# Writing out every batch of two attention stages in place of the engines' loops

### What is the reference?

```python
h = take(table, x)                                  # (8, 1024, 192)
h = h + attn(layernorm(h), Wq, Wk, Wv, Wo)          # causal softmax attention, 12 heads
x = layernorm(h)
qkv = x @ W1_w + W1_b                               # channel attention:
w = softmax(q(16 x N) @ k(N x 16) / sqrt(N))        # a 16 x 16 matrix for each head
a = (w @ v).reshape(B, N, D) @ W2_w + W2_b
x = layernorm_global(a + x, ln1_w, ln1_b)           # one mean and variance of the whole tensor
gate = softmax(mean(x @ r_w + r_b, over N)); vals, idx = top_k(gate, 2)
m = sum over the two chosen experts of vals * (gelu(x @ fc_w[e] + fc_b[e]) @ proj_w[e] + proj_b[e])
h = h + layernorm_global(m + x, ln2_w, ln2_b)
```

### Which lines change?

The loops go. `stretches` lists every batch (and every pair of the channel stage) by itself, with the counts that all batches before it have made, and `Numbers` gives plain integers, so that all waits are on constants and all addresses are fixed. The list of batch 0, of the middle batches and of the last one stay what they were; the expert stage is not touched.

```diff
 def stretches(head, parts):
-    out, start, first = [], dict(head.count), 0
+    out, start = [], dict(head.count)
     for order, times in parts:
-        out.append((times if times > 1 else None, first, order, dict(start)))
-        first += times
-        for kind, n in order.count.items():
-            start[kind] = start.get(kind, 0) + n * times
+        for _ in range(times):
+            out.append((len(out), order, dict(start)))
+            for kind, n in order.count.items():
+                start[kind] = start.get(kind, 0) + n
     return out
...
 class Numbers:
-    def __init__(self, start, per, loop, eng=None):
-        self.start, self.per, self.loop, self.eng, self.held = start, per, loop, eng, {}
+    def __init__(self, start):
+        self.start = start
     def __call__(self, kind, what, each=1, more=0):
-        fixed = each * (self.start.get(kind, 0) + what["before"].get(kind, 0)) + more
-        per = each * self.per.get(kind, 0)
-        if not per or isinstance(self.loop, int):
-            return fixed
-        if per not in self.held:
-            self.held[per] = self.eng.snap(self.loop * per)
-        return self.held[per] + fixed
+        return each * (self.start.get(kind, 0) + what["before"].get(kind, 0)) + more
...
         def run_batches(eng, work, parts):
-            for batches, first, order, start in parts:
-                if batches:
-                    with eng.Fori(0, batches) as b:
-                        work(order, Numbers(start, order.count, b, eng), b + first if first else b)
-                else:
-                    work(order, Numbers(start, {}, 0), first)
+            for b, order, start in parts:
+                work(order, Numbers(start), b)
```

More of the change, by code:

```diff
@@ L337, in run_stretches @@
         def run_stretches(eng, work, head, parts):
-            work(head, Numbers({}, {}, 0), 0)
+            work(head, Numbers({}), 0)
             run_batches(eng, work, parts)
         def run_batches(eng, work, parts):
-            for batches, first, order, start in parts:
-                if batches:
-                    with eng.Fori(0, batches) as b:
-                        work(order, Numbers(start, order.count, b, eng), b + first if first else b)
-                else:
-                    work(order, Numbers(start, {}, 0), first)
+            for b, order, start in parts:
+                work(order, Numbers(start), b)
         def wait(eng, sem, value):
@@ L543, in work @@
                                                pattern=[[0, GROUP], [1, P]], channel_multiplier=-1).then_inc(masked, 1)
-                            if order is STRETCHES[0][2]:
+                            if order is STRETCHES[0][1]:
                                 each = (B - 2) * TT // (G * TT)
@@ L548, in work @@
                                 gather(range(at, at + each))
-                    if order is STRETCHES[0][2]:
+                    if order is STRETCHES[0][1]:
                         land(range(2, B))
                 land([0])
-                work(HEAD, Numbers({}, {}, 0), 0)
+                work(HEAD, Numbers({}), 0)
                 gather(range(TT, 2 * TT))
```

### What did one profiled run look like?

How to read it: one execution, slowest core, us unless ns; L and a number is a source line. 1 busy time by engine, 2 the same in 40 slices (tenths; PEclk the granted TensorE clock), 3 DMA queues, 4 the chain that set the end, 5 groups by cost and what they waited for, 6 DMA issues and landing times. The chain is left out here.

```text
span 2011.1 us, 35409 instructions
## 1 busy us (share of the span) xinstructions
PE 1779.7 (88%) x10110; PEld 1125.9 (56%) x10110; DVE 1126.4 (56%) x3271; ACT 898.6 (45%) x1921; POOL 447.6 (22%) x443
## 2 busy tenths in 40 slices
PE   3889998998998998998999969888679999999990
PEld 2234444443443443443444338778669998999990
DVE  4777776676676776675776525656433223223207
ACT  1266565565565564664666622233133433333320
POOL 4254311111121111111121122122112102222115
PEclk9599999798899898997999878899779999999995
DMA  3454322222222343222222000000042012221003
GB/s 61 64 86 75 49 33 34 33 33 34 33 33 39 38 50 38 34 33 34 33 33 33 1 13 1 1 0 0 8 118 60 16 43 59 59 59 59 2 1 125
DMA packets 59301, 78.35 MB, mean 39 GB/s; under 512 B 10386, under 2 KB 35348, under 8 KB 59124
## 3 DMA queue, kind: packets, MB, share of 16 engines
q1 hardware_dynamic: 56052, 69.92, 21.0%
q0 software_dynamic: 3072, 6.30, 1.6%
HBM read 31.75 MB, written 6.29 MB: 19 GB/s over the span
## 5 line engine op out<-in xcount | busy, mean ns | idle before, releaser
L595 ACT ACTIVATE prob<-score_ps 128x512 f32<-128x512 f32 (+3 forms) x1152 | 530.8, 489 | 445.6 <-PE score_ps L753 431.5
L662 DVE CUSTOM_DVE_ANT_0 max_ps<-max_ps,mask 128x128 f32<-128x128 f32 (+3 forms) x768 | 371.2, 500 | 140.8 <-PE max_ps L736 114.8
L753 PE MATMUL score_ps<-qs,ks 98*128 98x512 bf16 (+3 forms) x1152 | 395.5, 352 | 50.6 <-issue 19.2
L736 PE MATMUL max_ps<-ks,qs 96*128 96x512 bf16 (+3 forms) x1152 | 391.1, 348 | 27.1 <-DVE maxima L662 11.6
L753 PEld LDWEIGHTS score_ps<-qs,ks 98*128 98x128 bf16 x1152 | 118.2, 104 | 384.5 <-ACT prob L595 269.6
L666 DVE TENSOR_REDUCE maxima<-max_ps 128x1 f32<-128x512 f32 x384 | 264.3, 688 | 104.1 <-PE max_ps L736 104.0
L542 POOL TENSOR_SCALAR_AFFINE_SELECT prob<-prob 128x512 f32<-128x512 f32 x192 | 122.1, 636 | 797.8 <-ACT prob L595 797.7
L1591 PE MATMUL z_ps<-pj,act_h 128*128 128x192 f32 x1536 | 278.3, 326 | 0.1
L1380 ACT ACTIVATE act_h<-fc_ps,fcb 128x512 f32<-128x512 f32 x192 | 132.0, 687 | 312.4 <-PE fc_ps L1578 312.4
L1591 PEld LDWEIGHTS z_ps<-pj,act_h 128*128 128x128 f32 x1536 | 256.3, 189 | 13.1 <-issue 0.4
L771 PE MATMUL o_ps<-prob,v 128*17 128x512 f32 (+3 forms) x2304 | 257.0, 517 | 3.9 <-POOL prob L542 3.1
(11 more groups left out here) (166 smaller groups left out, 2031.0 us busy)
## 6 DMA issues: line engine op xcount, KB each, us to landing
qs<-part SPq DMA_DIRECT2D x144, 128.0 KB
ks<-part SPq DMA_DIRECT2D x144, 128.0 KB
pj<-in_pj_w SPq DMA_DIRECT2D x16, 576.0 KB, 5.5
fc_raw<-in_fc_w SPq DMA_DIRECT2D x16, 384.0 KB, 3.7
fc_raw<-in_fc_w SPq DMA_DIRECT2D x32, 192.0 KB, 3.9
out_rows<-nrm SPq DMA_DIRECT2D x8, 768.0 KB, 3.9
qs<-shift_row SPq DMA_DIRECT2D x96, 4.0 KB
pjb<-in_pj_b SPq DMA_DIRECT2D x16, 96.0 KB, 6.0
```

Source lines behind the costliest of these rows:

```text
L595: act.activation(prob[:, w["before"].get("BLOCK", 0) % PROBS, w["h"], c:HALF], score_ps[:, w["before"].get("SCORE", 0) % 2, c:HALF], ACT.E ...
L662: dve.tensor_tensor_reduce(out=max_ps[:, n % MAX_BANKS, 0:keys], in0=max_ps[:, n % MAX_BANKS, 0:keys], in1=mask[:, HALF - keys:HALF], scal ...
L736: pe.matmul(max_ps[:, n % MAX_BANKS, 0:keys], qs[0:STACK, w["g"], w["h"], P * w["t"]:P * (w["t"] + 1)], ks[0:STACK, w["g"], w["h"], HALF * ...
L753: pe.matmul(score_ps[:, w["before"].get("SCORE", 0) % 2, c:HALF], ks[:, w["g"], w["h"], P * w["kt"]:P * (w["kt"] + 1)], qs[:, w["g"], w["h ...
```

### How fast was the old version?

| | |
|---|---|
| time before, median of 3 (lowest, highest) | 1998.34 us (1983.04 to 2007.95) |
| the profiled execution's own time | 2012.86 us |
| its span | 2011.1 us, 35409 instructions |
| TensorE (PE) busy | 1779.7 us, 88% |
| VectorE (DVE) busy | 1126.4 us, 56% |
| ScalarE (ACT) busy | 898.6 us, 45% |
| GpSimd (POOL) busy | 447.6 us, 22% |
| mean granted clock of TensorE | 0.911 |
| instruction queues q8 and q14 | 1.38 MB and 0.76 MB |

### What did the forecast say?

Where the change acts, TensorE was taken to bound the kernel. Five jumps at 9.7 to 11.9 us make 48 to 60, say 55, with 0 to 3 from the channel stage; 1998 - 55 gives 1943 us, range 1918 to 1968.

### What happened to the run time?

The kernel now needs 2.6% less time.

The changed kernel takes 1941.45 us (median of 4, 1939.96 to 1948.92); the kernel before took 1997.18 us (median of 4, 1983.04 to 2007.95: the three executions behind the 1998.34 us and one more). The ratio is 0.9735 with a 95% interval of 0.9689 to 0.9781. Timed again later, beside each other on one chip, the two took 1942.26 and 1994.74 us, a ratio of 0.9744 (0.9669 to 0.982).

A forecast was written before the change was run, and what follows sets the result against it.

The forecast's parts named there:

- The gaps and the clock behind them: Attention, five jumps back of the loop: TensorE's gap and the low clock behind it go, 9.7 to 11.9 us each.
- The dip behind the layer norm of the next batch: Attention, the later clock dip in each batch: it stays, since VectorE makes it and not the loop.
- The waits on registers count as nothing: Waits on registers that become constants: no gain counted, since TensorE is busy throughout.
- The channel stage gives 0 to 3 us: Channel stage: almost nothing, as batches follow at 29.8 and 29.6 us with or without a jump between them.
- The rival, that straight code waits for its instructions too: Each written-out batch waits for instructions like a jump, gap and low clock stay: 1995 to 2005 us; within 2% had 0.19.

### Why was the prediction right in the time, and wrong in what made it up?

**The main cause.** At each of the five jumps that attention's loop made, TensorE stood still for 3.3 to 4.2 us with nothing to wait for, and its clock then fell from 1.00 to 0.50 (2.4 to 1.2 GHz). Two stretches of 20 us behind a jump, the first and the third, show the shares (the clock is the third number from the end); by them some 17 and 6 us ran at half speed:

```profile
349.50:369.50 20.00, 20.00 (x76) 8.57 (x80) 9.41 (x37) 9.48 (x22) 4.21 (x5) 0.58 0.02 6
636.60:656.60 20.00, 18.05 (x88) 7.62 (x89) 13.08 (x56) 10.91 (x25) 6.05 (x8) 0.84 0.21 34
```

In each of these gaps the instruction queues brought in 3 or 4 packets. Written out, both the gap and the low clock behind it are gone: at the border of two batches the next matmul starts at once and the clock stays at 1.00, and the five periods that held a jump went from 708.9 us to 658.8 and 666.5 us in two traces of the changed kernel. With the loops gone and nothing put back but a pause of 3.6 us on TensorE at the same five places (and 7.2 us of VectorE's address work in the channel stage), the kernel took 2000.74 us beside 1942.26 for the changed one and 1994.74 for the one before. So standing still and the low clock behind it are enough to account for a jump's cost, though the pauses cost more than the jumps had, and why isn't shown. With the jumps gone and all counts and addresses still worked out from registers it took 1954.81 us, beside 1983.67 for the kernel before on that chip. Of the 55.7 us between the medians, some 34 went with attention's loop and 21 with that of the channel stage, by a run with attention alone written out (1963.25 us) that was made on another chip than the later timing.

The Trainium skill, "TensorE: Matmul & The Clock Gate", section "HAM oscillation — how this bites in real kernels", says that a kernel whose TensorE idles between bursts can start each burst at half the clock, and that this penalty comes on top of the idle time. The traces agree: pauses of 8.9 to 9.1 us cost 4.5 us each beyond their own length, with a granted clock of 0.50 behind them.

**The time.** Forecast 1943 us, measured 1941.45 (1942.26 in a later timing). The agreement is better than the sum deserved, and part of it is luck: two terms were off in opposite directions.

**The gaps and the clock behind them, 48 to 60 us.** The mechanism was right: the gap goes, and the low clock behind it goes. The dip behind the layer norm of the next batch was to stay; its gap of 1.36 us did, and the low clock behind it stayed for all five periods in one trace of the changed kernel and for three of five in the other. The size was read from one execution, 2012.86 us long, where the kernel's median is 1997.18: in that pair of traces the saving was 50.1 us, and 42.4 with the other trace of the changed kernel. By the timings it is less. With attention alone written out the kernel took 1963.25 us. That is 14 us under the kernel before on the same chip by the ratio of 0.9929, 20 by the medians (1983.67), and 34 under the 1997.18 of the first comparison; how much of this spread is the chip's isn't shown. The error was to take differences from a trace that lay 15 us above the median, in a quantity that varies from one execution to the next.

**The waits on registers count as nothing, since TensorE is busy throughout.** This held in attention: the five periods took 665.1 us with registers and without jumps, and 658.8 and 666.5 us in two traces with constants. In the channel stage the reason given doesn't hold. TensorE is busy there for 145.2 of 172.7 us before, and it waits for VectorE.

**The channel stage gives 0 to 3 us.** This is the step that failed. It gave 18.6 us in the profiled pair and about 21 us by the medians, 1963.25 us with its loop against 1941.45 and 1942.26 without (not timed beside each other). I had argued that its batches follow each other at 29.8 and 29.6 us whether a jump lies between them or not, so the loop costs nothing. That shows only that the jump stopped no engine for long in that trace. It says nothing of what every batch of the loop pays, and both of the batches compared were of the loop. The stage is a chain in which TensorE waits for VectorE, and VectorE read and wrote its rows at addresses from a register: with that alone put back, the stage went from 155.1 to 162.3 us, and with all waits in registers too it took 163.3 us. The other half of the 18.6 us, from 163.3 to 172.7, went with the loop itself; in those traces the clock is 0.93 without and 0.84 with it, and what lowers it is open. The right comparison stood in the kernel before, between looped and written-out batches, as it had been made for attention. There VectorE's statistics of an output start 0.27 to 0.29 us behind the addition before them in all 24 looped cases, and 0.03 to 0.04 us in the 8 written-out ones of the last two batches:

```profile
1392.73 0.56 DVE L1046 TENSOR_TENSOR nrm<-out_ps,nrm 128x384 f32 x1
1393.58 0.63 DVE L1050 BATCH_NORM_STATS2 row_stats<-nrm  x2 [0.28 <-DVE nrm L1046]
...
1417.94 0.56 DVE L1046 TENSOR_TENSOR nrm<-out_ps,nrm 128x384 f32<-128x384 f32 x1 [1.13 <-PE out_ps L1141]
1418.53 0.62 DVE L1050 BATCH_NORM_STATS2 row_stats<-nrm 128x6 f32<-128x192 f32 x2
```

**The rival, that straight code waits for its instructions too.** It named 1995 to 2005 us and didn't happen. No gap stands at the borders, and over the whole kernel the instruction queues moved 1.67 MB instead of 2.14. It had been set aside by the right row: batch 0, already written out, ran at a clock of 1.00.

### What carries over to other kernels?

Compare looped work with the same work outside the loop, not iterations with each other: equal iterations hide what each of them pays. Look for TensorE gaps of a few microseconds with the releaser "issue" at the border of iterations, look whether packets of the instruction queues fall into them, and add the low clock behind them: five gaps of 3.6 us on TensorE alone cost 5.6 us each in the fastest execution's trace and about 10 by the medians. On a chain with VectorE in it, count the addresses that come from registers: here they cost 0.28 us for each pair of operations, an addition and the statistics of its result.

### What did the runs show that I had not expected?

- The same jump of VectorE, in the same looped channel stage, left it still for 0.20 us in the kernel before and for 3.34 us once attention ahead of it had been written out, and TensorE then waited 3.90 us. In the first case no instructions were brought in within the 6 us around the jump, in the second 3 packets were. That fits a jump that is dear only where its target has to be brought in; no run here tested it by moving the code.
- The branch is not the cost of a jump. The Trainium skill, "Advanced Engine Details and Errata", section "Control Flow Timing", gives about 108 ns for a compare and branch. The traces agree so far as one jump of VectorE left it still for only 0.20 us, but TensorE's gaps are 3.3 to 4.2 us. With each jump announced at the head of its iteration they were 2.55 to 3.78 us, and the kernel took 2019.7 us; in its trace ScalarE stood still for 6.33 us at a place outside the loop.
- Writing out made the program bring in less code, 1.67 MB against 2.14, and execute 5565 instructions fewer.
- An addition to a semaphore takes TensorE's sequencer 0.15 us: 60 made a gap of 8.9 to 9.1 us, and 25 one of 3.56 to 3.72.
- It made the time steadier: the changed kernel's executions lie within 9 and 5 us in its two timings, those of the kernel before within 25, 46 and 27 us in its three, the longer ones at a lower mean clock.
